# Moving the last weight loads behind the first row of maxima, with a remade instruction order, in a two-layer transformer kernel

### What does this kernel compute?

```python
def layernorm(x): return (x - mean(x)) / sqrt(var(x) + 1e-5)

def attn0(x):      # 8 heads of 128, 2 kv heads, latent width 32
    q = (x @ wq).reshape(B, T, 2, 4, 128)
    k, v = latent(x @ wk_down) @ wk_up, latent(x @ wv_down) @ wv_up
    probs = softmax(where(causal, q @ k.T * 128 ** -0.5, min))
    return (probs @ v).reshape(B, T, 1024) @ wo

def ffn0(x):       # int8 quantised product
    q_x, q_r = round(x / s_x), round(rhs / s_r)      # s = absmax / 127
    return (q_x @ q_r) * s_x * s_r

def attn1(X):      # 16 heads of 8, rotary embedding on Q and K
    K, Q, V = split(X @ W_KQV.T)
    probs = softmax(where(causal, rope(Q) @ rope(K).T / sqrt(8), -inf))
    return (probs @ V) @ W_O.T

def ffn1(x):       # ternary weights: clip(round(w / mean|w|), -1, 1)
    return gelu(x @ ternary(W1).T + b1) @ ternary(W2).T + b2

x = layernorm(x + attn0(x)); x = layernorm(x + ffn0(x))
x = layernorm(x + attn1(x)); out = layernorm(x + ffn1(x))
```

### Which lines change?

Four things are done. The loads of the ternary weights ("W"), of the rotary table ("rope", now in two pieces, pair 0 and pairs 1 to 3) and of b2 become ordered steps of SyncE's queue behind move "X" 0. The scratch of the ternary weights, `tern`, moves from memory of its own (shared with x3, x3b and r2) into that of layer 0's queries QH and QL, so that the absolute sums wait for all moves of the queries. `WARM_UP` goes from 15 to 8, and 5 products of zeros are put ahead of round K (0, 0). The order of all engines is made anew: the scheduler keeps certain VectorE steps and GpSimd steps from overlapping (`SHARED`), some costs and landing times are new, and the tables `BONUS` and `EARLY` are replaced by others.

```diff
+ROPE_LOADS = (slice(0, 1), slice(1, PAIRS))
 LANDS = {
-    "WQ": 7200, "K": 7200, "V": 8500, "WVO": 20000, "rhs": 19300, "QD": 7200, "Q": 8500, "abs": 21300, "Y": 20000,
+    "WQ": 4200, "K": 6750, "V": 9000, "WVO": 15000, "rhs": 15000, "QD": 6750, "Q": 9200, "Y": 17000,
 }
-WARM_UP = 15
-KEEP_WARM = {}
+WARM_UP = 8
+KEEP_WARM = {"K (0, 0)": 5}
 COST = {
...
-    "RSB": ..., "SUM": (("pe", 119), ("dve", 380)), ...
+    "RSB": ..., "SUM": (("pe", 119), ("dve", 600)), ...
-    "KS": (("pe", 870), ("dve", 606)), "QS": (("pe", 444), ("dve", 342)), ...
+    "KS": (("pe", 870), ("dve", 830)), "QS": (("pe", 444), ("dve", 620)), ...
...
+SHARED = {"split": 200, "scale": 400, "norm1": 0, "norm2": 300, "norm3": 0, "norm4": 0, "FF": 450, "rot": 0, "r1": 0, "p3": 0, "rhs": 0, "SUM": 340}
...
+        "abs": lambda: [moved("W", 0)] + [moved("Q", (g, j)) for g in range(KV0) for j in range(REP)],
...
+    chains += [[("move", "W", 0), ("move", "rope", 0), ("move", "rope", 1), ("move", "b2", 0)]]
...
+def shared_port(step, n):
+    if stages(step)[n][0] != "dve":
+        return None
+    return SHARED.get(step[1])
...
-        now = max(ready, clock[engine] + switch(step, n))
+        now = clock[engine] + switch(step, n)
+        if step[0] == "round" and n == 0 and KEEP_WARM.get(f"{step[1]} {step[2]}", 0):
+            now = max(now, held[banks[-PT_RING]] + 157 if len(banks) >= PT_RING else 0) + 216 * KEEP_WARM[f"{step[1]} {step[2]}"]
+        now = max(now, ready)
+        shares = shared_port(step, n)
+        if shares is not None:
+            now = max(now, clock["pool"] - shares)
+        elif engine == "pool" and now >= port[0]:
+            now = max(now, port[1])
         end = clock[engine] = now + parts[n][1]
+        if shares is not None:
+            port = [now + shares, end]
...
 BONUS = {
-    "WQ": -31900, "K": -2700, "QD": 24300, "Q": 60100, "V": -34100, "WVO": -138400, ...
+    "WQ": -82500, "K": 94800, "QD": 49700, "Q": 19700, "V": -84100, "WVO": -856200, ...
...
-        tern, x3, x3b, r2 = views("tern", (0, (3, FF), F32), (0, (PAIRS, D), F32), (PAIRS * D, (PAIRS, D), F32), (2 * PAIRS * D, (PAIRS, D), F32))
+        x3, x3b, r2 = sb("x3", [P, PAIRS, D]), sb("x3b", [P, PAIRS, D]), sb("r2", [P, PAIRS, D])
...
-        QH, QL, hT = views("QHL", (0, (KV0, T - PAIR * DIRECT), F32R), (KV0 * (T - PAIR * DIRECT), (KV0, T - PAIR * DIRECT), F32R), (0, (FK, PAIRS, P), F32))
+        QH, QL, tern, hT = views("QHL", (0, (KV0, T - PAIR * DIRECT), F32R), (KV0 * (T - PAIR * DIRECT), (KV0, T - PAIR * DIRECT), F32R),
+                                 (0, (2, FF), F32), (0, (FK, PAIRS, P), F32))
...
             sp.dma_start(xr[:, :, :], xr_d.rearrange("(t p) d -> p t d", p=P)).then_inc(in_xr, 16)
-            sp.wait_ge(in_B, 16)
-            sp.dma_start(packB[:, late:], packB_d[:, late:]).then_inc(in_W, 16)
-            sp.dma_start(rope[:, :, :, :], rope_d).then_inc(in_rope, 16)
-            sp.dma_start(b2[:, :], b2_d.rearrange("(a n) -> a n", a=1).to_broadcast([P, D])).then_inc(in_b2, 16)
             for _, name, arg in ORDER["sp"]:
...
+                elif name == "W":
+                    sp.dma_start(packB[:, late:], packB_d[:, late:]).then_inc(in_W, 16)
+                elif name == "rope":
+                    of = ROPE_LOADS[arg]
+                    sp.dma_start(rope[:, of, :, :], rope_d[:, of]).then_inc(in_rope, 16)
+                elif name == "b2":
+                    sp.dma_start(b2[:, :], b2_d.rearrange("(a n) -> a n", a=1).to_broadcast([P, D])).then_inc(in_b2, 16)
...
                 elif a[0] == "abs":
                     act.wait_ge(in_W, 16)
+                    for g in range(KV0):
+                        for j in range(REP):
+                            act.wait_ge(qt_in[g][j], 16 * 3)
...
                 elif name == "KS":
                     if arg == 0:
                         dve.wait_ge(in_rope, 16)
+                    if arg == ROPE_LOADS[1].start:
+                        dve.wait_ge(in_rope, 32)
```

More of the change, by code:

```diff
@@ L184 @@
 LANDS = {
-    "WQ": 7200, "K": 7200, "V": 8500, "WVO": 20000, "rhs": 19300, "QD": 7200, "Q": 8500, "abs": 21300, "Y": 20000,
+    "WQ": 4200, "K": 6750, "V": 9000, "WVO": 15000, "rhs": 15000, "QD": 6750, "Q": 9200, "Y": 17000,
 }
-LANDED = {"Q": 1500, "X": 1300, "KA": 1430, "KB": 1430, "KW": 2100, "QC": 1800, "QA": 2600, "QS": 1800}
-ISSUE = {"Q": 1900, "KA": 1050, "KB": 950, "KW": 480, "QC": 1450, "QA": 1750, "QS": 1450, "out": 380}
-WARM_UP = 15
-KEEP_WARM = {}
+LANDED = {"Q": 1500, "X": 1300, "KA": 1430, "KB": 1430, "KW": 2100, "QC": 1800, "QA": 2600, "QS": 1800, "W": 4000, "rope": 5000, "b2": 2500}
+ISSUE = {"Q": 1900, "KA": 1050, "KB": 950, "KW": 480, "QC": 1450, "QA": 1750, "QS": 1450, "out": 380, "W": 400, "rope": 600, "b2": 1500}
+WARM_UP = 8
+KEEP_WARM = {"K (0, 0)": 5}
 COST = {
@@ L198 @@
     "V": (("pe", 1734), ("act", 500)), "WVO": (("pe", 445), ("dve", 335)), "RHS": (("pe", 72), ("dve", 140)),
-    "RSB": (("pe", 240), ("dve", 198)), "SUM": (("pe", 119), ("dve", 380)), "X": (("pe", 113), ("act", 174)), "F": (("pe", 440), ("dve", 485)),
+    "RSB": (("pe", 240), ("dve", 198)), "SUM": (("pe", 119), ("dve", 600)), "X": (("pe", 113), ("act", 174)), "F": (("pe", 440), ("dve", 485)),
     "FE": (("pe", 110), ("dve", 330)),
@@ L298, in needs_of @@
             return [r("Q", arg[0])]
-        return [{"out": lambda: p("norm4", arg), "KA": lambda: p("p1", arg), "KB": lambda: p("p2", arg), "KW": lambda: p("p3", arg), "QC": lambda: moved("KA", arg),
+        return [{"W": lambda: (("move", "X", 0), 0), "rope": lambda: (("move", "W", 0), 0), "b2": lambda: (("move", "W", 0), 0), "out": lambda: p("norm4", arg), "KA": lambda: p("p1", arg), "KB": lambda: p("p2", arg), "KW": lambda: p("p3", arg), "QC": lambda: moved("KA", arg),
                  "QA": lambda: moved("KB", arg), "QS": lambda: moved("KW", arg)}.get(name, lambda: r(name, arg))()]
@@ L311, in needs_of @@
         "XT": lambda: [p("norm2", arg), p("rhs")],
-        "KS": lambda: [r("XT", arg)] + ([p("rot", arg - 1)] if arg else []), "QS": lambda: [r("XT", arg)], "V1": lambda: [r("XT", arg)],
+        "KS": lambda: [r("XT", arg), moved("rope", min(arg, 1))] + ([p("rot", arg - 1)] if arg else []), "QS": lambda: [r("XT", arg)], "V1": lambda: [r("XT", arg)],
         "own": lambda: [p("norm2", arg)] + ([p("own", arg - 1)] if arg else []), "rot": lambda: [r("KS", arg), r("QS", arg)] + ([p("p3", arg - 1)] if arg else []),
         "p1": lambda: [p("rot", arg)] + ([moved(name, arg - 2) for name in ("KA", "KB", "KW")] if arg >= 2 else []), "r1": lambda: [p("p1", arg)], "p2": lambda: [p("r1", arg)], "p3": lambda: [p("p2", arg)],
-        "A1": lambda: [r("F", NG0 + arg)] + ([r("FE")] if arg == PAIRS - 1 else []), "Z": lambda: [r("A1", arg), p("own", arg)], "norm3": lambda: [r("Z", arg)], "XT3": lambda: [p("norm3", arg)],
+        "A1": lambda: [r("F", NG0 + arg)] + ([r("FE")] if arg == PAIRS - 1 else []), "Z": lambda: [r("A1", arg), p("own", arg)], "norm3": lambda: [r("Z", arg), moved("b2", 0)], "XT3": lambda: [p("norm3", arg)],
         "O": lambda: [r("H", (mlp_first(arg), FK - 1)), p("ternary", (1, 3))], "norm4": lambda: [(("late", LATE.index(("O", arg))), 0) if arg in MLP_SLOTS else r("O", arg)],
@@ L417, in engine_orders @@
     line = {}
+    port = [0, 0]
     def switch(step, n):
@@ L483 @@
 BONUS = {
[4 rows of a table removed]
-    "FE": 38100, "H": -275200, "O": 96300, "exp": -400, "values": -130600, "max": 50600, "split": 565700, "X": 720700, "rhs": -400, "RHS": -267600,
-    "RSB": -28000, "abs": -330700, "SUM": -113700, "ternary": 16300,
[4 rows of a table added]
+    "take_end": -4900, "FE": 300, "H": -188900, "O": 3100, "exp": -6400, "values": -151000, "split": 1065400, "X": 157700, "rhs": 465300,
+    "RHS": -799800, "RSB": 4400, "abs": -26300, "SUM": 133200, "ternary": -500,
 }
 EARLY = {
[88 rows of a table removed]
[89 rows of a table added]
 }
@@ L1427, in consume @@
                         dve.wait_ge(in_rope, 16)
+                    if arg == ROPE_LOADS[1].start:
+                        dve.wait_ge(in_rope, 32)
+                    if arg == 0:
                         for g in range(KV0):
```

### What does the profiler show before the change?

The page is one execution under the profiler, slowest core; times in us unless marked ns, Lnnn a source line. Parts: engine busy times, 40 slices in busy tenths (PEclk is TensorE's granted clock), DMA queues, the critical chain, the costliest instruction groups (busy, mean ns, idle before and its releaser), DMA issues.

```text
span 218.6 us, 6852 instructions; the slowest of 8 cores (216.2 to 218.6 us)
## 1 busy us (share of the span) xinstructions
PE 198.9 (91%) x2573; PEld 125.9 (58%) x2573; DVE 171.5 (78%) x574; ACT 127.6 (58%) x262; POOL 82.3 (38%) x136
## 2 busy tenths in 40 slices
PE   7999599999789999999898999999689999999782
PEld 2567455666455675586465446776556656665371
DVE  0389479999999999999988989999750999950572
ACT  2233637467545368369567536786457778789720
POOL 8810112369976505725325313534042110031161
PEclk9999979999999999999999999999957999999999
DMA  5978001233000000260331250000034000000001
GB/s 138 261 144 270 20 5 44 57 86 98 20 0 0 5 0 1 62 142 26 89 91 39 61 106 5 3 4 3 1 110 95 4 4 4 5 4 3 0 12 39
DMA packets 16944, 11.26 MB, mean 51 GB/s; under 512 B 7045, under 2 KB 16005, under 8 KB 16773
## 3 DMA queue, kind: packets, MB, share of 16 engines
q1 hardware_dynamic: 16848, 10.64, 19.4%
q0 software_dynamic: 64, 0.18, 0.5%
HBM read 6.90 MB, written 2.23 MB: 42 GB/s over the span
## 4 chain that ended last, share of the span: by engine, by line
DVE 35%; PE 35%; issue 13%; ACT 5%; DMA 4%; POOL 4%; SPq 1%; DVEq 0%; POOLq 0%; ACTq 0%
DVE scratch L1568 11%; PE ps_acc L1010 5%; DVE mx L1571 5%; PE ps_st L1021 4%; PE ps_acc L1003 3%; PE ps_s L1021 3%; PE ps_s L1018 3%; ACT probs L1134 3%; PE ps_st L1095 3%; PE ps_st L1027 3%; DVE x L1359 3%; DMA queries<-mrow 2%; PE ps_st L1018 2%; PE ps_pt L897 2%; DVE r L1422 2%
## 5 line engine op out<-in xcount | busy, mean ns | idle before, releaser
L1134 ACT ACTIVATE probs<-ps_st 128x512 f32<-128x512 f32 x152 | 84.5, 595 | 39.3 <-PE ps_st L1095 27.0
L1568 DVE CUSTOM_DVE_ANT_0 scratch<-ps_s,causal 128x256 bf16<-128x256 f32 (+3 forms) x128 | 63.2, 515 | 7.7 <-PE ps_s L1018 6.2
L1571 DVE TENSOR_REDUCE mx<-ps_s 128x1 f32<-128x512 f32 x64 | 43.8, 684 | 6.7 <-PE ps_s L1021 6.2
L1275 POOL TENSOR_SCALAR_AFFINE_SELECT probs<-probs 128x512 f32<-128x512 f32 (+1 forms) x40 | 21.9, 551 | 70.3 <-ACT probs L1134 69.7
L1018 PE MATMUL ps_s<-KT,queries 96*128 96x512 f32 (+2 forms) x96 | 33.3, 414 | 0.9 <-DVE mx L1568 0.3
L1095 PE MATMUL ps_st<-queries,KT 98*128 98x512 f32 x72 | 29.8, 458 | 2.5 <-DMA queries<-mrow 2.5
L1018 PEld LDWEIGHTS ps_s<-KT,queries 96*128 96x128 f32 x96 | 17.3, 193 | 11.6 <-DVE mx L1568 5.5
L1021 PE MATMUL ps_st<-QZ,KF 103*32 103x256 bf16 x464 | 22.3, 281 | 1.0 <-ACT probs L1134 0.3
L1003 PE MATMUL ps_acc<-probs,V 128*9 128x128 f32 x576 | 23.0, 281 | 0.0
L1010 PE MATMUL ps_acc<-probs,V 128*32 128x256 f32 (+1 forms) x320 | 22.0, 365 | 0.0
L1010 PE MATMUL ps_acc<-probs,ones 128*32 128x256 f32 (+1 forms) x320 | 21.4, 358 | 0.0
(11 more groups left out here) (171 smaller groups left out, 304.5 us busy)
## 6 DMA issues: line engine op xcount, KB each, us to landing
queries<-QHL SPq DMA_DIRECT2D x24, 64.0 KB, 2.1
rope<-rope_in SPq DMA_DIRECT2D x1, 1024.0 KB, 9.7
keys<-kq SPq DMA_DIRECT2D x8, 128.0 KB, 1.9
KF<-keys SPq DMA_DIRECT2D x4, 256.0 KB
packB<-packB_in SPq DMA_DIRECT2D x1, 963.0 KB, 10.4
xT<-xT_in SPq DMA_DIRECT2D x2, 256.0 KB, 6.2
xr<-xr_in SPq DMA_DIRECT2D x1, 512.0 KB, 16.3
packB<-packB_in SPq DMA_DIRECT2D x1, 512.0 KB, 7.6
```

Source lines behind the costliest of these rows:

```text
L1134: act.activation(probs[:, e % PROBS_RING, :], ps_st[e % ST_RING][:, :], ACT.Exp, scale=SCALE[GROUPS[E_STEPS[e][0]][0]]).then_inc(st_free, 1)
L1275: return pool.affine_select(out=view, in_=view, compare_op=ALU.is_ge, fill=0.0, base=0, pattern=[[0, heads], [1, P]], channel_multiplier=-1)
L1568: dve.tensor_tensor_reduce(out=scratch[:, m % 2, 0:w], in0=src, in1=(causal0, causal1)[l][:, 512 - w:512], scale=1.0, scalar=LOWEST, op0=A ...
L1571: dve.reduce_max(dst, src, axis=AX.X).then_inc(s_free, 1)
```

### What were the times without the change?

| what | value |
|---|---|
| time before | 221.64 us, median of 3 (219.91 to 224.16) |
| the profiled execution, its own time | 220.34 us |
| its span, slowest core (all: 216.2 to 218.6) | 218.6 us |
| TensorE busy | 198.9 us, 91% |
| VectorE busy | 171.5 us, 78% |
| ScalarE busy | 127.6 us, 58% |
| GpSimd busy | 82.3 us, 38% |
| mean granted TensorE clock, core 2 | 0.974 |
| chain that ended last | VectorE 35%, TensorE 35%, issue 13%, ScalarE 5%, DMA 4%, GpSimd 4% |

### Faster or slower?

The edit cost 4.1% of the run time.

The changed kernel takes 230.03 us (median of 4 runs, 229.22 to 234.91) against 221.12 us before on the same chip: 1.041 times, with a 95% interval of 1.033 to 1.049. It is slower by 9 us, where 217.1 us had been forecast. The profiled execution took 230.38 us; the spans of its cores lie between 219.3 and 228.5 us, 216.2 to 218.6 us before. TensorE's busy time rises from 198.9 to 201.1 us and VectorE's falls from 171.5 to 170.6 us: no work was added, the cores wait longer. The ratios leave out executions in which part of the cores ran slower at a lower clock (here the one of 234.91 us), and the medians do not.

A forecast was written before the change was run, and what follows sets the result against it. The prediction took the kernel to hang on the small first row of maxima queued behind three loads, with everything behind it chained. Gains of 2.5 + 1.7 + 0.5 = 4.7 us led to 217.1 us, range 213.5 to 220.5.

The forecast's parts named there:

- The first gap closes: TensorE's idle stretch from 22 to 25 us, waiting for the first 4 KB row of negated maxima, closes: 2.5 us.
- The first gap and the clock behind it: 2.5 us of idle TensorE before the exponential path, plus 1.7 us if the following 6 us run at 2.4 GHz.
- Everything behind it is chained: The gains at the start and first row of maxima, 4.7 us, should reach the end, less the second row's loss.
- The sum alone: Gains of 2.5 us from the gap, 1.7 from the clock and 0.5 from the warm-up: 4.7 us.
- the way to slower: Moved loads delay the second row 3 us, the clock falls there, the remade order costs 2 us: 223 us or more; 0.06.
- The remade order is worth nothing on average: Over the other 190 us, the same instructions in a new order change nothing on average, give or take 2 us.
- The shorter warm-up gains 0.5 us: At the start, 8 warm-up products instead of 15 let the first real product start earlier, gaining about 0.5 us.
- The absolute sums cost little: Waiting for the queries' moves costs the sums little, as the ternary weights are wanted only in the last stage; no size.

### Why was the prediction wrong?

The forecast was 217.1 us, between 213.5 and 220.5, with a chance of 0.06 on slower. Measured: 230.03 us against 221.12 us, 1.041 of before. The main cause is that the second small row of maxima now stands in SyncE's queue right behind 1.5 MB of loads: with the loads put back to the front, and nothing else changed, the kernel took 220.93 us.

*The first gap closes, as the small row no longer queues behind the bulk: it closes, but in this kernel not by the move.* In the kernel after TensorE starts the first exponential products at 28.02 us without idle time before them, where it had waited 2.5 us before. But the remade order issues that row only at 25.04 us, against 18.85 us before, and with the loads at the front no core waited more than 0.2 us for it either. So in the remade order the move had almost nothing left to gain there. In the old order it did close most of the gap: with the rotary table and b2 behind the row, waits of up to 2.5 us fell to 1.2 us at most.

*The first gap and the clock behind it are worth 2.5 + 1.7 = 4.2 us: mis-sized.* With the rotary table and b2 alone moved behind the first row in the old order, most of the gap was gone and the clock was at 1.00, and the kernel took 0.993 (0.988 to 0.998) of before, 1.5 us. I read the gap and the clock on core 2, the worst. On cores 0, 3, 5, 6 and 7 the wait had been 1.3 to 2.0 us with no fall of the clock behind it, and core 1 did not wait at all, so less came back there.

*"Everything behind it is chained, so it should reach the end, less what the second row of maxima may lose": the step that failed.* This is the main cause of the measured outcome. The sum alone gives 221.64 - 4.7 = 216.9 us, so the forecast left 0.2 us for that row. It was issued right behind 1.5 MB of loads and took 9.18 us to land on core 7; TensorE waited 3.0 to 6.7 us for it, by core, then ran up to 13 us at 1.2 GHz. With the loads put back to the front and all else as changed, the kernel took 220.93 us, 0.987 of before: the place of the loads costs 9 us by the medians, 12 by the ratios. With the two loads issued right behind the second row instead, no core waited more than 0.3 us for a row. With the row late but TensorE kept busy by products of zeros, the clock stayed at 1.00 on core 7 and about 3 us came back, so a third or more of the loss is the clock. I had written the right mechanism down as the way to slower, with 3 us for the wait and 2 us for the remade order, and gave slower 0.06; the wait was mis-sized, and the remade order cost nothing. The number was at hand: the rotary load alone had taken 9.7 us from issue to landing in the kernel before, and the change puts both loads between two rows. In the kernel before the rows were issued 11.5 us apart (18.85 and 30.4 us, core 2), more than those 9.7 us. But the remade order brings them to 3.1 us of each other (25.04 and 28.10 us, core 7). The cost of a place in a queue can't be read from the old order when the order is remade as well.

The Trainium skill's page "DMA: Bandwidth & Descriptors", section "Queues, rings and completion order", says that each of the DMA engines consumes its descriptors in ring order. By that a small transfer issued behind bulk on SyncE's queue starts only when the bulk ahead of it has been taken up, whatever it is for; the traces agree, with 9.18 us behind 1.5 MB against 2.57 us for the first row of the variant with the loads behind the second one.

*The remade order is worth nothing on average, give or take 2 us: about right, if anything too low.* Order, scratch and warm-up together, with the loads at the front, gave 0.987 (0.978 to 0.997), so 1 to 5 us gained. Part of that may be the first gap, which that order closes by itself. I did not take the three apart.

*The shorter warm-up gains 0.5 us: not so for the slowest core.* With 8+5 products of zeros the cores part into two kinds. On core 3 of the kernel after, then on core 7:

```profile
4.45 1.05 PE L912 MATMUL ps_pt<-packA 128*128 128x32 f32 x8
5.34 1.24 PE L1068 MATMUL ps_pt<-scratch 128*128 128x512 bf16 x5
6.42 1.02 PE L916 MATMUL ps_pt<-xT,packA 128*96 128x512 f32 x2
...
9.75 0.47 PE L1048 MATMUL ps_s<-KT,queries 96*128 96x256 f32 x2
```

```profile
4.63 1.75 PE L912 MATMUL ps_pt<-packA 128*128 128x32 f32 x8
6.20 2.32 PE L1068 MATMUL ps_pt<-scratch 128*128 128x512 bf16 x5
8.31 1.53 PE L916 MATMUL ps_pt<-xT,packA 128*96 128x512 f32 x2
...
12.15 0.47 PE L1048 MATMUL ps_s<-KT,queries 96*128 96x256 f32 x2
```

The same five products take 1.24 and 2.32 us: core 3 runs them at 2.4 GHz, core 7 at 1.2. The first score product starts at 9.8 to 10.3 us on four cores and at 12.2 to 12.8 us on the other four; before it was 10.8 to 11.8 us on all. Since the slowest core is the time, the start should lose up to 1 us rather than gain 0.5. In the kernel with the loads at the front, which has the same short warm-up and no late row, the start parts the cores too: the three that started late (12.6 to 12.9 us) have spans of 217.7 us on average, the five early ones (10.0 to 10.5 us) 216.0 us. All this is read from the traces; putting the old warm-up back gave 232.17 us and could not show it beside the late row, so its price stays open.

*The absolute sums cost little where they wait for the moves of the queries: not contradicted.* What they cost when they stand early is seen in the old order: with the loads behind the first row and the sums left where they were, ScalarE stood 5.5 us and the kernel took 224.85 us, 1.012 of before.

### What carries over to other kernels?

A bulk load that is moved out of the way of one small transfer is moved into the way of the next: list everything that is issued on that queue within the load's landing time, in the new order, and see who waits for each. 1.5 MB cost 9 us ahead of the second row and 4 us behind it, where the moves of the queries stood next (medians, against the same kernel with the loads at the front); 1 MB with 6 us of free queue behind it gained 1.5 us. Price such a move on all cores and with the clock: a wait of 3.0 us left the clock of core 0 alone, and behind 3.4 us core 3 ran 13 us at half speed. Ask as well whether a new order has already closed the gap that the move is for. And move the load's first reader along with it.

### What did the runs show of the hardware?

The clock of TensorE rises at different times on different cores under the same instructions: with 8+5 products of zeros, cores 3 to 6 started their first score product 2 to 3 us earlier than cores 0, 1, 2 and 7, while with 15 products, in the kernel before, all cores lay within 1.0 us of each other. Which cores are late is not fixed: with the loads at the front it was cores 2, 6 and 7.

The time at half the clock doesn't follow the length of the wait. In the kernel after, waits of 3.4, 3.9, 6.2 and 6.7 us (cores 3, 2, 4 and 7) were followed by 12 to 13 us of work at 0.50, but waits of 3.4, 4.8 and 5.0 us (cores 6, 5 and 1) by 3 to 4 us only, and 3.0 us (core 0) by none.

Keeping TensorE busy with zeros through a wait kept the clock at 1.00, on all cores but core 2 of the traced execution, and gave back about 3 us. The Trainium skill's page "TensorE: Matmul & The Clock Gate", in "Part 1: The HAM clock gate", gives 1.2 GHz for the idle or cold array and 2.4 GHz for the busy one; the granted clocks of 0.50 after the wait and 1.00 with the zeros in it agree.

The landing time of the same transfer differs by core: behind equal bytes the second row was issued at 28.13 us on core 0 and 28.10 us on core 7, and its first product started at 34.54 and 38.10 us.
